# Ninth gather of each group of 32 destinations from 112 partitions in place of 128, and a check that counts from where the loaded list begins

## The chip, the cores and the metric

The kernel runs on one core of one Trainium2 chip. The metric is the device time of one execution in microseconds (us); lower is better. The times below come from runs of the same program on the same kind of chip; the rows come from one profiled execution.

## What is computed

Two graph layers over 2500 nodes with 1024 features. The first normalises x, multiplies by four weight matrices (heads), and for each of 80000 edges mixes the projected row of the source node into the destination node with softmax weights. The second multiplies the normalised result by a matrix made of the edges whose two ends are both under 1024. Cut to what matters here:

```python
def _L0_gnn_ref(h, W, a_l, a_r, src, dst):
    z = jnp.einsum('ni,hif->nhf', h, W)
    el = jnp.einsum('nhf,hf->nh', z, a_l)
    er = jnp.einsum('nhf,hf->nh', z, a_r)
    e = jax.nn.leaky_relu(el[src] + er[dst], NEG_SLOPE)
    m = jax.ops.segment_max(e, dst, num_segments=N)
    ex = jnp.exp(e - m[dst])
    s = jax.ops.segment_sum(ex, dst, num_segments=N)
    alpha = ex / s[dst]
    out = jax.ops.segment_sum(alpha[:, :, None] * z[src], dst, num_segments=N)
    return out.reshape(N, HEADS * OUT_FEAT)

def _L1_gnn_ref(x, nnz_weight, bias, edge_index):
    row, col = (edge_index[0], edge_index[1])
    W = jnp.zeros((OUTDIM, INDIM), dtype=nnz_weight.dtype).at[row, col].add(nnz_weight)
    return x @ W.T + bias

edge_index = jnp.stack([src, dst])
x = x + _L0_gnn_ref(jnp.maximum(_layernorm(x), 0.0), W, a_l, a_r, src, dst)
x = x + _L1_gnn_ref(jnp.maximum(_layernorm(x), 0.0), edge_weight, bias, edge_index)
```

The edges are drawn at random and then sorted by dst, so the edges of 32 neighbouring destinations lie in one run of the list, some 1024 of them.

## The kernel before

**Two stages.** The first (up to about 269 us) normalises 20 tiles of 128 nodes, projects them on TensorE and stores each projected row (1032 fp32 words, 4128 bytes) to a table `zrows` in HBM. The second goes over 79 groups ("windows", q = 0 to 78) of `SUB` = 32 destinations, four windows to a block of 128 nodes, and attends; beside it, the second layer's matrix is built in the first blocks, and its products are made for blocks that are done.

**A window.** VectorE finds, in the first stage, where the edges of each window begin in the sorted list (`find_starts`). GpSimd then loads for every window the `WIN` = 1152 edges from there on (or the last 1152 of the list, where fewer are left) in three indirect loads (L479), and they are turned so that edge number i of a window stands at chunk i // 128, partition i % 128: `C` = 9 chunks. From window 2 on an edge that is not of the window's own 32 destinations gets `FARSRC` added to its source, so that its index is out of the bounds of `zrows` and its row is not moved.

**The gathers.** `gather` (L507 to L519, on GpSimd) issues nine indirect DMAs for a window, one a chunk, each 128 indices, one for a partition, into `rows[:, sl, c, :]`. `rows` has two slots, and window q takes slot q % 2, so a gather waits until TensorE is through with the same chunk of window q - 2 (`rows_used`, L514), and the first of a window waits until VectorE has written its indices (`idx_ready`, L512). Each gather raises a semaphore of its third of the chunks (`gathered`), by 16. The last window (`ENDQ`, 4 destinations) issues its last two chunks alone.

**The window's work.** VectorE waits for all nine chunks (`scores`, first work L824), makes the logits, writes the next indices (`take_idx`, L788), spreads the probabilities over 32 columns (`weigh`, L842) and prepares the next window (L793 to L805). TensorE (`attend`, L1534) multiplies the spread probabilities of 128 edges by the 128 gathered rows, 16 products a chunk, and always over all 128 partitions: places that belong to no edge of the window have probability zero there.

**The check.** `check_starts` (L667 to L684, on VectorE, in the first stage) takes the difference between each window's beginning and the next one's, and its largest must be at most 1152. With the other conditions it makes `flag`, which every engine reads: it chooses this path, or a general one that goes over the whole edge list for every window.

Of the kernel before, what the change touches and what calls it, by code (L numbers as in the profile page):

```python
# [6 lines left out]
ALU, ACT, AX = mybir.AluOpType, mybir.ActivationFunctionType, mybir.AxisListType  # L7

P = 128
N, D, E = 2500, 1024, 80000  # L10
# [6 lines left out]
NSUB = TILES * SPB  # L17
C = 9
WIN = C * P
GROUPS = 3  # L20
GCH = C // GROUPS
COLS = E // P
# [9 lines left out]
ENDQ = -(-N // SUB) - 1  # L32
# [39 lines left out]
def gnn_kernel(nc, x, src, dst, edge_weight, W, a_l, a_r, bias, out):  # L72
    with ExitStack() as ctx:
        def sb(name, shape, dt=FP32):
            return ctx.enter_context(nc.sbuf_tensor(name, shape, dt))

        def sem(name):
            return ctx.enter_context(nc.semaphore(name))


        zrows = nc.dram_tensor("zrows", [N, ROW], FP32).ap()
# [3 lines left out]
        rows = sb("rows", [P, 2, C, ROW])  # L85
# [40 lines left out]

        slots = [stage_w[0:NSUB, i * WIN:(i + 1) * WIN] for i in range(4)]
        dst_i, src_i, w_f = slots[0].bitcast(I32), slots[1].bitcast(I32), work[0:NWSUB, 0:WIN]
        dst_f, src_f = slots[2:]
# [25 lines left out]
        idxr = sb("idxr", [P, 2, C], U32)  # L155
# [29 lines left out]
        ge = sb("ge", [P, NSUB])  # L185
        notge = sb("notge", [P, NSUB])
        pick = sb("pick", [P, NSUB])
        starts_f = sb("starts_f", [1, NSUB + 1])
        diff = sb("diff", [1, NSUB + 8])
# [87 lines left out]
        gather_turn = sem("gather_turn")  # L277
        gathered = [[sem(f"gathered{i}_{g}") for g in range(GROUPS)] for i in range(2)]
        er_diag_ready = sem("er_diag_ready")
# [59 lines left out]
        def _(sp):  # L339
# [98 lines left out]
            with sp.Else():  # L438
                for sl in range(2):
                    for g in range(GROUPS):  # L440
                        sp.wait_ge(gathered[sl][g], 16 * GCH)
# [9 lines left out]
        def _(pool):  # L451
            step = Chain(pool, pool_done)
# [19 lines left out]

            last_start = pool.to_reg(E - WIN)
            pool.wait_ge(starts_ready, 1)
# [32 lines left out]
            def gather(q, s, reuse, start=0):  # L507
                sl = s % 2
                for c in range(start, C):
                    if c == start:  # L510
                        pool.wait_ge(idx_ready, q + 1)
                        pool.sem_inc(gather_turn, 1)  # L512
                    if reuse:
                        pool.wait_ge(rows_used, C * (q - 2) + c + 1)  # L514
                        pool.sem_inc(gather_turn, 1)
                    pool.indirect_dma_start(rows[:, sl, c, :], None, zrows[:, :],  # L516
                                            bass.IndirectOffsetOnAxis(ap=idxr[:, sl, c:c + 1], axis=0),
                                            bounds_check=limit, oob_is_err=False
                                            ).then_inc(gathered[sl][c // GCH], 16)  # L519

            for s in range(2):
                gather(s, s, False)
            fit = fits(pool)
            with pool.If(fit):
                for s in range(2, SPB):
                    gather(s, s, True)
                with pool.Fori(1, TILES - 1) as b:
                    for s in range(SPB):
                        gather(SPB * b + s, s, True)
                for q in range(SPB * (TILES - 1), ENDQ):  # L530
                    gather(q, q % SPB, True)
                gather(ENDQ, ENDQ % SPB, True, C - ENDC)
# [18 lines left out]
        def _(v):  # L551
            step = Chain(v, dve_done)
# [97 lines left out]
            def find_starts():  # L650
# [12 lines left out]
                v.wait_ge(counts_ready, 1)  # L663
                nc.vector.tensor_scalar(start_u[0:NSUB, :], cnt[0:NSUB, 2:3], float(E - WIN), None, ALU.min
                                        ).then_inc(starts_ready, 1)

            def check_starts():  # L667

                v.wait_ge(counts_turned, 1)
                counts = turn[0:1, 200:200 + NSUB]  # L670
                step.link(nc.vector.tensor_copy(starts_f[0:1, 0:NSUB], counts))
                step.link(nc.vector.memset(starts_f[0:1, NSUB:NSUB + 1], float(E)))
                step.link(nc.vector.tensor_tensor(diff[0:1, 0:NSUB], starts_f[0:1, 1:NSUB + 1], starts_f[0:1, 0:NSUB],
                                                  ALU.subtract))
                step.link(nc.vector.reduce_max(diff[0:1, NSUB:NSUB + 1], diff[0:1, 0:NSUB], AX.X))
                step.link(nc.vector.tensor_scalar(diff[0:1, NSUB + 1:NSUB + 2], turn[0:1, 300:301], 0.0, None,
                                                  ALU.is_equal))
                step.link(nc.vector.scalar_tensor_tensor(diff[0:1, NSUB + 2:NSUB + 3], diff[0:1, NSUB:NSUB + 1],
                                                         float(WIN), diff[0:1, NSUB + 1:NSUB + 2],
                                                         ALU.is_le, ALU.mult))  # L680
                nc.vector.scalar_tensor_tensor(diff[0:1, NSUB + 2:NSUB + 3], diff[0:1, ENDQ:ENDQ + 1],
                                               float(ENDC * P), diff[0:1, NSUB + 2:NSUB + 3], ALU.is_le, ALU.mult
                                               ).then_inc(starts_checked, 1)
                v.wait_ge(starts_checked, 1)  # L684
# [19 lines left out]

            z_pair(1, (find_picks, find_starts))
            z_pair(2, (check_starts, lambda: None))
            outer, n0 = step, step.n
            with v.Fori(3, TILES // 2 - 1) as g:
                step = Chain(v, dve_done, n0 + (g - 3) * PAIR_LINKS)
                z_pair(g)  # L710
                assert step.n == PAIR_LINKS, step.n
            step = outer
# [62 lines left out]
            def build_lows(q, first=False):  # L775

                if not first:
                    v.wait_ge(picks_used, GROUPS * q)
                step.link(nc.vector.tensor_tensor(
# [36 lines left out]
            def scores(b, s, end=False):  # L816

                q, sl = SPB * b + s, s % 2
                if end:
                    v.wait_ge(gathered[sl][GROUPS - 1], 16 * (GCH * (2 * b + s // 2) + ENDC))  # L820
                else:
                    for g in range(GROUPS):
                        v.wait_ge(gathered[sl][g], 16 * GCH * (2 * b + s // 2 + 1))
# [903 lines left out]
```

## Time and profile before

| | us |
|---|---|
| median of 3 runs | 1276.61 |
| lowest and highest | 1272.98, 1280.44 |
| the profiled execution | 1277.24 |
| its span, first to last instruction | 1275.4 |
| first gather issued, last gather issued | 269.5, 1222.3 |

Read it so. The span has three parts: 269 us of projection, 953 us from the first gather to the last, and 53 us of tail. In the middle part five engines and the 16 DMA engines work beside each other, two windows deep. Busy times are of the instruction alone; on GpSimd the 0.30 us between two gathers are its sequencer's, and count as idle. The DMA share is the mean over 16 engines of the time in which packets were on their way; the records of one engine's packets can overlap a little, so that the share can go slightly over 1.

### The profile page before, as it was taken

Reading aid. Unit: us, or ns where it says so; the run is one execution under the profiler, and the core shown is the slowest. Engines: PE = TensorE matmul, PEld = TensorE weight load, DVE = VectorE, ACT = ScalarE, POOL = GpSimd, SP = SyncE. Lnnn points to the kernel's source line nnn. Section 1 sums busy time; section 2 is a strip of 40 time slices with the busy share of each in tenths; the row PEclk is TensorE's granted clock in tenths of the full one; section 3 lists DMA queues with packets and bytes.
Section 4 is the critical chain, followed back from the end, with each engine's and each line's share of the span. In section 5 each row is a group of like instructions: output and inputs, shape, how many; then the busy total and the mean of one; then the engine's idle time right before and its main releaser. Section 6 shows DMA issues by size and latency. Waiting matters only on the chain.

```text
span 1275.4 us, 39445 instructions
## 1 busy us (share of the span) xinstructions
PE 1025.5 (80%) x15186; PEld 781.4 (61%) x15186; DVE 1077.3 (84%) x2515; ACT 512.8 (40%) x961; POOL 723.7 (57%) x728
## 2 busy tenths in 40 slices
PE   5999999927778877877875668889889879886686
PEld 2444444516667666666765557777777767775575
DVE  6888888759898988998986889999999999988783
ACT  4323222207677776776772232322223232222230
POOL 1010000047777767777677777777777777777720
PEclk9999999968899988989889789999999999988898
DMA  7222222159999999999999999999999999999940
GB/s 257 84 95 99 99 83 75 51 221 388 369 379 380 345 368 372 363 381 359 355 399 352 383 365 392 372 384 401 360 377 409 376 380 397 363 404 384 379 170 29
DMA packets 120145, 389.08 MB, mean 305 GB/s; under 512 B 22877, under 2 KB 26973, under 8 KB 120080
## 3 DMA queue, kind: packets, MB, share of 16 engines
q0 software_dynamic: 101616, 332.67, 68.8%
q1 hardware_dynamic: 18464, 55.52, 11.8%
q8 instruction: 43, 0.70, 0.2%
q14 instruction: 22, 0.18, 0.0%
HBM read 403.63 MB, written 24.75 MB: 336 GB/s over the span
## 4 chain that ended last, share of the span: by engine, by line
DVE 47%; PE 18%; DMA 16%; issue 13%; POOL 4%; DVEq 1%; ACT 0%; POOLq 0%; ACTq 0%
DMA rows<-zrows,idxr 15%; PE acc L1534 8%; DVE work L842 7%; PE acc L1424 4%; DVE work L797 4%; DVE er_e L801 4%; PE acc L1507 4%; POOL rows L516 4%; DVE stats L556 3%; DVE work L600 2%; DVE rs L572 2%; DVE hT_lo L592 2%; PE tb L1424 2%; DVE osum L614 2%; DVE rs L573 1%
## 5 line engine op out<-in xcount | busy, mean ns | idle before, releaser
L516 POOL DMA_INDIRECT rows<-zrows,idxr x704 | 715.0, 1016 | 435.3 <-DMA zrows<-osum 196.5
L1534 PE MATMUL acc<-rows,work 128*32 128x257 bf16 (+1 forms) x11264 | 358.4, 289 | 120.6 <-DVE work L842 114.7
L1534 PEld LDWEIGHTS acc<-rows,work 128*32 128x32 bf16 x11264 | 316.7, 102 | 164.4 <-DVE work L842 88.5
L1507 PE MATMUL acc<-work 128*128 128x256 f32 x576 | 163.0, 448 | 70.7 <-DVE work L782 70.7
L1253 ACT ACTIVATE turn<-logit 128x36 f32<-128x36 f32 x79 | 16.1, 204 | 503.3 <-DVE logit L827 503.3
L842 DVE TENSOR_TENSOR work<-work,turn 128x768 bf16<-128x768 bf16 x235 | 210.2, 949 | 4.3 <-DVE turn L836 0.2
L1424 PE MATMUL acc<-rows,hT_hi 128*128 128x512 bf16 x640 | 194.9, 387 | 9.2 <-DVE er_t L600 3.4
L1507 PEld LDWEIGHTS acc<-work 128*128 128x128 f32 x576 | 128.3, 228 | 105.6 <-DVE work L782 83.4
L1263 ACT ACTIVATE osum<-acc,rden 32x256 f32<-32x256 f32 x316 | 147.1, 465 | 18.7 <-DVE rden L853 13.2
L1306 ACT ACTIVATE work<-iota_w,w_code 128x256 f32<-128x256 f16 x288 | 124.5, 495 | 2.3 <-PE acc L1507 1.5
L1424 PE MATMUL acc<-rows,hT_lo 128*128 128x512 bf16 x320 | 123.3, 385 | 0.0
L1424 PEld LDWEIGHTS acc<-rows,hT_hi 128*128 128x128 bf16 x640 | 62.0, 99 | 86.4 <-issue 5.9
L797 DVE TENSOR_TENSOR work<-work,small 128x1152 f32<-128x1152 bf16 x79 | 107.0, 1355 | 6.8 <-PE small L1554 1.9
L801 DVE TENSOR_REDUCE er_e<-work 128x36 f32<-128x1152 f32 x79 | 106.9, 1353 | 2.7
L1424 PE MATMUL tb<-w_hi,hT_hi 128*128 128x256 bf16 x384 | 106.5, 277 | 3.1 <-DVE hT_lo L908 3.1
L1424 PE MATMUL tb<-w_lo,hT_hi 128*128 128x256 bf16 x384 | 106.2, 277 | 0.0
L1424 PE MATMUL tb<-w_hi,hT_lo 128*128 128x256 bf16 x384 | 106.2, 277 | 0.0
L1310 ACT ACTIVATE work<-work,ones 128x768 f32<-128x768 f32 x96 | 89.8, 936 | 3.1
L600 DVE CUSTOM_DVE_ANT_0 work<-acc,work 128x256 f32<-128x256 f32 x160 | 67.9, 424 | 5.5
L824 DVE TENSOR_TENSOR logit<-er_e,rows 128x36 f32<-128x36 f32 x79 | 15.4, 196 | 66.2 <-DMA rows<-zrows,idxr 60.3
L1424 PE MATMUL acc<-w_hi,hT_hi 128*128 128x256 bf16 x256 | 69.9, 273 | 0.0
L1424 PE MATMUL acc<-w_lo,hT_hi 128*128 128x256 bf16 x256 | 69.8, 273 | 0.0
(163 smaller groups left out, 1203.1 us busy)
## 6 DMA issues: line engine op xcount, KB each, us to landing
xt<-in_x SPq DMA_DIRECT2D x29, 512.0 KB, 3.7
rows<-zrows,idxr POOLq DMA_INDIRECT x704
zrows<-osum SPq DMA_DIRECT2D x19, 516.0 KB, 2.9
out<-yo SPq DMA_DIRECT2D x11, 512.0 KB
yo<-in_x SPq DMA_DIRECT2D x9, 512.0 KB
rows<-in_L_gnn_W SPq DMA_DIRECT2D x8, 512.0 KB, 8.9
x_d<-xt SPq DMA_DIRECT2D x8, 512.0 KB
xd<-x_d SPq DMA_DIRECT2D x8, 512.0 KB, 7.0
```

The lines of the kernel that those rows point to most:

```text
L516: pool.indirect_dma_start(rows[:, sl, c, :], None, zrows[:, :], bass.IndirectOffsetOnAxis(ap=idxr[:, sl, c:c + 1], axis=0), bounds_check=l ...
L556: step.link(nc.vector.bn_stats(stats[:, 6 * j:6 * j + 6], xs[:, 512 * j:512 * j + 512]))
L600: ins = nc.vector.tensor_tensor_reduce(out=junk[:, 0:F], in0=acc[slot][:, h * F:(h + 1) * F], in1=vec[:, h * F:(h + 1) * F], scale=1.0, sc ...
L797: nc.vector.tensor_tensor(expand, half.unsqueeze(2).to_broadcast([P, C, HEADS, SUB]), er_p[:, :, s, :].unsqueeze(1).to_broadcast([P, C, HE ...
L801: step.link(nc.vector.tensor_reduce(er_e[:, :, :].rearrange("p c h -> p (c h)"), expand.rearrange("p c h d -> p (c h) d"), AX.X, ALU.add))
L842: nc.vector.tensor_tensor(spread[s % 2][:, cs], hot[s % 2][:, cs].unsqueeze(2).to_broadcast([P, GCH, 2 * HEADS, SUB]), prob_x[:, cs, :].un ...
L1263: ins = nc.scalar.activation(osum[0][SUB * s:SUB * (s + 1), h * F:(h + 1) * F], at[part, :], ACT.Copy, scale=rden[part, 2 * (s % 2) + 1:2 ...
L1306: nc.scalar.activation(codes[:, c, :], iota_w[:, :], ACT.Abs, bias=w_code[:, bass.ds(q * C + c, 1)], scale=-1.0).then_inc(codes_marked, 1)
L1310: nc.scalar.activation(part, part, ACT.Relu, bias=ones[:, 0:1], scale=-1.0).then_inc(codes_ready, 1)
L1424: ins = mm(to, a, w[:, k, cols], start=(n == 0), stop=(n == 3 * KD - 1))
L1507: ins = mm(acc[0][:, HIGH * s:HIGH * (s + 1)], lows[:, c, :], codes[:, c, :], start=(c == 0), stop=(c == C - 1))
L1534: ins = mm(at[SUB * h:SUB * (h + 1), 0:n], spread[sl][:, c, 2 * h + t, :], z[:, z0:z0 + n], start=(c == start and t == 0 and lo == 0), sto ...
```

## The change

`TOP` = 112 and `FITS` = 8 x 128 + 112 = 1136 are new. The gather of the ninth chunk (c = 8) takes 112 indices and writes 112 partitions for the windows 2 to 77; the two first windows, whose rows are the first to fill the slots, and the last window's two gathers stay at 128. The check now takes each window's end less the place where its loaded list begins (the smaller of its own beginning and E - 1152), over the windows 0 to 77, and asks that the largest be at most 1136 rather than 1152; that is two small VectorE instructions more. Nothing else differs.

```diff
+TOP = 112
+FITS = (C - 1) * P + TOP
@@ gather
-                    pool.indirect_dma_start(rows[:, sl, c, :], None, zrows[:, :],
-                                            bass.IndirectOffsetOnAxis(ap=idxr[:, sl, c:c + 1], axis=0),
+                    n = TOP if c == C - 1 and reuse and not start else P
+                    pool.indirect_dma_start(rows[0:n, sl, c, :], None, zrows[:, :],
+                                            bass.IndirectOffsetOnAxis(ap=idxr[0:n, sl, c:c + 1], axis=0),
@@ check_starts
-                step.link(nc.vector.reduce_max(diff[0:1, NSUB:NSUB + 1], diff[0:1, 0:NSUB], AX.X))
+                step.link(nc.vector.tensor_scalar(ge[0:1, :], starts_f[0:1, 0:NSUB], float(E - WIN), None, ALU.min))
+                step.link(nc.vector.tensor_tensor(ge[0:1, :], starts_f[0:1, 1:NSUB + 1], ge[0:1, :], ALU.subtract))
+                step.link(nc.vector.reduce_max(diff[0:1, NSUB:NSUB + 1], ge[0:1, 0:ENDQ], AX.X))
@@
-                                                         float(WIN), diff[0:1, NSUB + 1:NSUB + 2],
+                                                         float(FITS), diff[0:1, NSUB + 1:NSUB + 2],
```

On VectorE, the check before (after it the next tile's statistics follow; `starts_f` holds the beginnings, `diff` the differences):

```order
L671 COPY starts_f<-turn 1x80
L672 MEMSET starts_f 1x1
L673 TENSOR_TENSOR diff<-starts_f 1x80
L675 TENSOR_REDUCE diff<-diff 1x1
L676 TENSOR_SCALAR diff<-turn 1x1
L678 SCALAR_TENSOR_TENSOR diff<-diff 1x1
L681 SCALAR_TENSOR_TENSOR diff<-diff 1x1
L556 BN_STATS stats<-xt 128x6 x2
```

The same place now (lines are three further on, and `ge` is a scratch tile):

```order
L674 COPY starts_f<-turn 1x80
L675 MEMSET starts_f 1x1
L676 TENSOR_TENSOR diff<-starts_f 1x80
L678 TENSOR_SCALAR ge<-starts_f 1x80
L679 TENSOR_TENSOR ge<-starts_f,ge 1x80
L680 TENSOR_REDUCE diff<-ge 1x1
L681 TENSOR_SCALAR diff<-turn 1x1
L683 SCALAR_TENSOR_TENSOR diff<-diff 1x1
L686 SCALAR_TENSOR_TENSOR diff<-diff 1x1
L559 BN_STATS stats<-xt 128x6 x2
```

Two instructions stand between the beginnings and the reduction that did not. No instruction of another engine is moved, and on GpSimd the ninth gather has another size in its place.

## Rows read from the trace of the kernel before

**Rows 1.** The page: busy us, share of span, instructions of each engine.
```profile
PE 1025.5 (80%) x15186; PEld 781.4 (61%) x15186; DVE 1077.3 (84%) x2515; ACT 512.8 (40%) x961; POOL 723.7 (57%) x728
```

**Rows 2.** Windows view: stretch, busy us of each engine, clock, DMA share, GB/s.
```profile
core 0: us, PE busy (x) PEld busy (x) DVE busy (x) ACT busy (x) POOL busy (x), PEclk, DMA share, GB/s
300.00:400.00 100.00, 81.30 (x1454) 67.90 (x1455) 90.30 (x156) 76.49 (x150) 74.36 (x76) 0.93 0.99 372
...
600.00:700.00 100.00, 75.49 (x1297) 62.68 (x1295) 82.41 (x150) 59.88 (x118) 73.40 (x74) 0.88 0.97 370
...
900.00:1000.00 100.00, 86.83 (x1580) 74.67 (x1584) 91.78 (x210) 26.50 (x54) 75.52 (x73) 0.94 1.00 382
...
1100.00:1222.00 122.00, 92.11 (x1874) 77.79 (x1865) 100.97 (x215) 26.35 (x58) 92.05 (x91) 0.90 1.00 383
```

**Rows 3.** DMA view, 700 to 1222 us: packets, MB, share of 16 engines.
```profile
DMA packets 60591, 200.07 MB, mean 383 GB/s; under 512 B 12168, under 2 KB 12168, under 8 KB 60564
...
q0 software_dynamic: 55668, 181.86, 91.1%
q1 hardware_dynamic: 4896, 17.83, 8.9%
```

**Rows 4.** The page, whole span: DMA queues, and packets by size.
```profile
DMA packets 120145, 389.08 MB, mean 305 GB/s; under 512 B 22877, under 2 KB 26973, under 8 KB 120080
...
q0 software_dynamic: 101616, 332.67, 68.8%
```

**Rows 5.** GpSimd's gathers by line: duration ns min/median/max, first and last start.
```profile
L516 POOL DMA_INDIRECT rows<-zrows,idxr x704: 984/990/2004, 269.5 to 1222.3; - x176
```

**Rows 6.** Timeline of GpSimd: a steady stretch (start us, us).
```profile
829.28 0.99 POOL L516 DMA_INDIRECT rows<-zrows,idxr  x1 [0.30 <-PE acc L1534]
830.57 0.99 POOL L516 DMA_INDIRECT rows<-zrows,idxr  x1 [0.30 <-issue]
831.87 1.53 POOL L516 DMA_INDIRECT rows<-zrows,idxr  x1 [0.30 <-issue]
```

**Rows 7.** Waits of GpSimd from 700 to 1222 us: us, times, longest.
```profile
POOL rows L516 <- issue: 77.3, 252, 0.6
POOL rows L516 <- PE acc L1534: 41.4, 107, 2.3
POOL rows L516 <- DVE idxr L788: 7.6, 25, 0.3
```

**Rows 8.** Waits of VectorE, whole span: the longest.
```profile
DVE logit L824 <- DMA rows<-zrows,idxr: 60.3, 31, 7.8
```

**Rows 9.** The edge loads by line: 80, 80 and 32 partitions, duration ns.
```profile
L479 POOL DMA_INDIRECT rows<-in_dst,start_u x1: 1131/1131/1131, 63.5 to 63.5; - x1
L479 POOL DMA_INDIRECT rows<-in_src,start_u x1: 954/954/954, 64.9 to 64.9; - x1
L479 POOL DMA_INDIRECT work<-in_edge_weight,start_u x1: 911/911/911, 66.2 to 66.2; - x1
```

**Rows 10.** DMA view, 65 to 69.9 us: packets of the edge loads.
```profile
DMA packets 241, 0.89 MB, mean 182 GB/s; under 512 B 48, under 2 KB 48, under 8 KB 240
...
q0 software_dynamic: 240, 0.88, 70.9%
```

**Rows 11.** Lines by form: the check's instructions, busy us, mean ns.
```profile
L671 DVE COPY starts_f<-turn 1x80 f32<-1x80 f32 x1 | 0.2, 229 | 0.1
L673 DVE TENSOR_TENSOR diff<-starts_f 1x80 f32<-1x80 f32 x1 | 0.2, 229 | 0.0
```

**Rows 12.** Windows view of the first stage from 60 us on.
```profile
60.00:269.00 209.00, 197.03 (x985) 96.97 (x983) 173.58 (x618) 56.19 (x72) 5.28 (x5) 0.98 0.24 83
```

## Prediction

> **What bounds the kernel now.** I read the shares first. VectorE is the busiest engine over the span, at 84% [rows 1], and the gathers run from 269.5 to 1222.3 us [rows 5], three quarters of the time, so the question is what sets the pace of that stretch: 953 us for 78 full windows, 12.2 us each. The windows view answers it. From 900 us on the 16 DMA engines stand at a mean share of 1.00, VectorE at 0.92, TensorE at 0.87, GpSimd at 0.76 [rows 2]. In the earlier parts the DMA share is 0.97 to 0.99 and VectorE at 0.82 to 0.90. GpSimd is nearer to full than its busy share says: a gather is 0.99 us and 0.30 us of its sequencer, 1.29 us apart when nothing holds it back [rows 6]. From 700 to 1222 us it was idle for 126.3 us before 384 gathers [rows 7]; 384 x 0.30 is 115 of these, so real waiting is some 11 us of 522. Two things are therefore nearly full, the transfers and GpSimd, and VectorE stands idle for a gathered row 60.3 us in all [rows 8].
>
> Next, is it the DMA engines' mean or the fullest of them? From 700 to 1222 us the gathers' queue moved 181.86 MB [rows 3], which is 44,055 rows of 4128 bytes, 2753 an engine. Its share of 91.1% of 522 us is 475.5 us an engine; the packets under 512 B, 760 an engine at some 0.01 us, take about 7 of them, and 468 us / 2753 gives 0.170 us a row. The records overlap slightly (the shares of rows 3 sum to just over 100%), so this is the upper side of a row's price. The work is not even over the engines. A full chunk gives each engine 8 rows, but the ninth chunk holds only the edges past 1024. From the reference's own draw of dst: of the windows 2 to 77, 38 have more than 1024 edges, they hold 1042 rows in ninth chunks, and these stand in the lowest partitions. Who moves them is in the packet records: chained by time (one packet starts as the last of its engine ends), one engine's share of a partly filled gather is most often four rows and then four skipped ones, 56 of the 122 such shares that can be followed; if an engine had eight neighbouring partitions, some 12 would be expected. So neighbouring partitions go in fours. I take a first engine with partitions 0 to 3 and one more group of four some way up; counted over the draw with that group at 32, it carries 191 rows of ninth chunks, and in all 5055 rows where the mean is 4870, 3.8% more. A mean share of 1.00 with overlap then means that the first engine never rests in the second half. The Trainium skill ("DMA: Bandwidth & Descriptors", The descriptor swizzle) gives engine 0 the partitions 0 to 3 and 32 to 35 of a 128-partition transfer; the groups of four in this trace agree, and the place of the second group no row here shows (without it the first engine would have 145).
>
> **The change, part by part.** Its own time is 1277.24 us for the profiled execution, 0.6 us over the median 1276.61.
>
> *Does it take the same path?* The check's new largest value, from the same draw, is 1122 edges, for window 77, whose list begins at 78848, 1027; both under 1136. The path is the same.
>
> *Two VectorE instructions in the check.* Neighbours with the same 80 elements on one partition are 0.229 us [rows 11], so 2 x 0.229 = 0.46 us. They lie in the first stage, where TensorE is busy 197.03 of 209 us and VectorE 173.58 [rows 12]: TensorE is the cover, and the flag is read only at its end. Counted at 0; 0.5 us if the cover were gone.
>
> *GpSimd's instruction for 76 ninth gathers.* No 112 is in the trace. The nearest rows are 0.990 us for 128 partitions [rows 5], 0.954 for 80 and 0.911 for 32 [rows 9] (1.131 is the first such instruction, 58 us after anything else on the engine). That is 0.75 to 0.9 ns a partition, so 16 fewer save 12 to 14 ns, 1.0 us in all. The other end, a cold 1.131 each time, would cost 0.14 x 76 = 10.7 us; I take the saving, since two of the three odd sizes lie on the line. While the first DMA engine sets the pace this is hidden: 0 in the sum, 1.0 us if GpSimd sets it.
>
> *Skipped rows.* An index out of bounds costs a packet under 512 B. 704 gathers x 128 are 90,112 indices, of which 332.67 MB / 4128 make some 80,400 rows with the edge loads left aside; the rest, 9,700, and 16 x 704 semaphore packets are near the 22,877 small ones [rows 4]. With 112 indices, 1216 skipped packets vanish, one an engine for each ninth gather: 76 x 0.01 = 0.8 us. The bytes moved do not change: places past 1136 never belonged to a window.
>
> *The sharing of the ninth chunk.* This is the term that decides. A transfer of 112 partitions gives each engine 112 / 16 = 7. That an odd size still uses all engines the edge loads show: 240 packets are 80 + 80 + 32 rows and 48 for semaphores, 16 a transfer, and all three spread [rows 10]. Which seven the trace does not tell, and it decides, since only the lowest partitions hold rows. Bounds: (a) seven neighbours, partitions 0 to 6 to the first engine: counted over the draw it carries 240 rows instead of 191, +49, x 0.170 = +8.3 us; (b) every 16th partition: 85 rows instead of 191, -106 x 0.170 = -18.0 us; (c) groups kept as they are: 0. I take (a), the plain division of 112 neighbours by 16; groups of four, which rule 128, do not divide 7. By the Trainium skill (the same page, Why a DMA increments its semaphore by 16 and not by 1) some direct copies of other sizes get a run of ceil(partitions/16) on each engine, 100 partitions on engines 0 to 14; by that rule the sum is (a), and no row here shows it for an indirect one.
>
> Of the +49, 30 fall to windows 36 to 77, where the DMA share is 1.00: 5.1 us in full. The other 19 fall to the first part, share 0.97 to 0.99, where the first engine has slack in some windows: I count half of 3.2, 1.6. The first engine also loses 49 + 76 = 125 skipped packets, -1.2 us. Sum: 5.1 + 1.6 - 1.2 + 0 + 0 = +5.5 us. The profiled execution would be 1282.7, the median 1282.1 us, +0.43%.
>
> **The rivals.**
>
> *Even spread (b).* The first engine falls to the mean, and 18 us of transfer time leave the chain. But GpSimd is next: it has 11 us of real waiting in 700 to 1222 [rows 7], and perhaps 10 in the rest; its 1.0 us counts here. 10 to 15 us faster, about 1265. For it: nothing in the rows speaks against it but the fours of 128. Against it: neighbouring partitions share an engine in every gather seen.
>
> *No change of load (c), or the extra rows are absorbed.* Sharing goes by partition number whatever the size, or GpSimd at 98% is the true pace and the first engine has 1% in hand. Then what is left is -0.8 to -1.8 us, or up to +3: 1275 to 1279.5. For it: GpSimd is as near to full as the DMA, and VectorE waits for rows only 60 us.
>
> *Slower, outright.* As (a), but the first engine is the pace in every window, and the nine chunks' wait (L824) ends with its last packet. The full +8.3 and a window's uneven steps on top: a window of 7 or more extra edges has three more rows there, 0.5 us, in 30 windows, 15 us if those of them that gain back (over 35 edges) have nothing to give. 1284.5 to 1290. It decides from the point at which the first engine has no slack before 700 us.
>
> *It doesn't do what it says.* If the check failed, the general path would run; two passes of 125 steps a window, with five gathers each at 1.29 us, are over 100 ms. The counts exclude it but for an error of mine: 0.01. A slow form of the 112 instruction on GpSimd, +10.7: 0.03.
>
> **How the numbers follow.** A difference of 0.5%, 6.4 us, is about what a measurement of this kernel can tell from no change. Forecast (1279.5 to 1284.5): 0.42. Outright slower: 0.17. No change of load or absorbed: 0.26. Even spread: 0.11. The two of the last paragraph: 0.04. The forecast's case lies over 1283.0 for about a third of its chance. Slower: 0.14 + 0.17 + 0.04 = 0.35. Faster: 0.11 and a little of the third case, 0.13. Same: 0.52. The range leaves out the even spread but its edge, and the ends: 1270 to 1288.
>
> **What the profile after would show.** The small packets fall by 1216 to about 21,660, bytes the same [rows 4]. GpSimd's shortest gathers go from 0.984 us to some 0.97. The gathers' stretch grows from 953 to about 958 us, the DMA's mean share from 900 us on falls by about 0.01 while VectorE's wait at L824 grows past 60 us by some 5. First stage and tail stay. If instead the stretch shrinks by over 5 us with a higher rate of transfer, it was (b); if the small packets fall and all else stays, (c). What would make it wrong: a first engine that isn't the fullest, another division of 112, or a pace that GpSimd sets.

## The result, and the profile after

The kernel got slower, by 1.2%: 1291.95 us median (1288.67 to 1293.56, 4 runs) against 1275.76 us (4 runs), a ratio of 1.0119, 95% interval [1.0099, 1.0140]. The forecast was 1282.1 us, and its range ended at 1288. The sign of its likeliest case was right, the size was a third.

The page of the kernel after: busy times, then packets by size and the gathers' queue, then the two lines that wait for or issue gathers.

```profile
PE 1028.0 (80%) x15166; PEld 783.9 (61%) x15186; DVE 1077.6 (84%) x2517; ACT 512.4 (40%) x961; POOL 726.9 (56%) x728
...
DMA packets 118929, 389.08 MB, mean 302 GB/s; under 512 B 21661, under 2 KB 25757, under 8 KB 118864
...
q0 software_dynamic: 100400, 332.67, 69.0%
...
L519 POOL DMA_INDIRECT rows<-zrows,idxr x704 | 718.1, 1020 | 444.0 <-DMA zrows<-osum 197.8
...
L829 DVE TENSOR_TENSOR logit<-er_e,rows 128x36 f32<-128x36 f32 x79 | 15.5, 196 | 76.5 <-DMA rows<-zrows,idxr 70.8
```

The work is the same [rows 1]. Exactly 1216 packets under 512 B are gone and not a byte [rows 4]. VectorE waits 70.8 us for rows, 60.3 before [rows 8].

Its gathers by line, durations in ns and first and last start; and the windows view of the stretches of rows 2, and of the first stage:

```profile
L519 POOL DMA_INDIRECT rows<-zrows,idxr x704: 986/991/1948, 270.4 to 1233.7; - x176
```

```profile
core 0: us, PE busy (x) PEld busy (x) DVE busy (x) ACT busy (x) POOL busy (x), PEclk, DMA share, GB/s
60.00:269.00 209.00, 193.44 (x967) 96.70 (x981) 173.39 (x616) 56.17 (x72) 5.28 (x5) 0.99 0.24 83
...
900.00:1000.00 100.00, 85.14 (x1552) 72.85 (x1553) 88.75 (x203) 25.82 (x52) 74.26 (x71) 0.93 0.99 371
...
1100.00:1222.00 122.00, 91.09 (x1776) 75.25 (x1773) 99.15 (x215) 27.64 (x59) 91.91 (x91) 0.90 1.00 373
```

The stretch from the first to the last gather is 963.3 us where it was 952.8 [rows 5]: 10.5 of the 14.2 us of span are there, 0.9 lie ahead of it and 2.8 in the tail. GpSimd's shortest gather is 986 ns, not the 970 that I wanted from fewer partitions. The most telling line is 1100 to 1222 us: the DMA share is 1.00 as before, and the rate is 373 GB/s where it was 383 [rows 2]. The engines are as busy and move less. Had the first engine been the pace alone, the others would have rested and the share have fallen. So packets got slower, which no part of my sum had. The 100 or 122 us of one line are few windows; over 700 to 1222 us as a whole the difference is smaller and goes the same way, 378 GB/s for 383 [rows 3] and 91.5% of the engines' time for 91.1%:

```profile
DMA packets 59200, 197.41 MB, mean 378 GB/s; under 512 B 11423, under 2 KB 11423, under 8 KB 59173
...
q0 software_dynamic: 54409, 179.68, 91.5%
```

The packet records, counted from 290 us on, show which packets. "Slow" is a 4128-byte row that took 170 to 350 ns, and the last column is their time over 160 ns each, divided by 16 engines:

| kernel | slow rows | over 160 ns, us an engine |
|---|---|---|
| before | 3.1% | 9.2 |
| after | 6.7% | 23.7 |

The slow rows number some 2430 before and 5310 after, 2880 more.

The records also show how 112 are shared. They can be chained by time (one packet starts as the last of its engine ends), so far as the links can be followed, and one engine's share of a gather then shows its rows and skipped packets. Shares that move nothing have eight skipped packets 234 times and seven 21 times in the kernel before; after, eight 26 times and seven 246 times. Shares of four rows and four skipped packets, 42 before, are 2 now. If an engine took every 16th partition, shares of one row and six skipped packets would be common (196 over the draw), and none is among those followed. Seven neighbouring partitions go to one engine, case (a).

### The profile page after: what moved, and what is told of

Same layout as the page of the kernel before. It is cut to its first block, busy times and chain, and to the rows that moved or that the text cites. A ratio compares the mean times of both kernels' runs of the same rounds, so it can differ in the third digit from the quotient of the medians.

```text
span 1289.6 us, 39427 instructions
## 1 busy us (share of the span) xinstructions
PE 1028.0 (80%) x15166; PEld 783.9 (61%) x15186; DVE 1077.6 (84%) x2517; ACT 512.4 (40%) x961; POOL 726.9 (56%) x728
## 4 chain that ended last, share of the span: by engine, by line
DVE 47%; DMA 18%; issue 14%; PE 13%; POOL 5%; ACT 1%; DVEq 1%; POOLq 0%; ACTq 0%
DMA rows<-zrows,idxr 16%; DVE work L847 7%; PE acc L1539 5%; POOL rows L519 5%; PE acc L1512 4%; DVE work L802 4%; DVE er_e L806 4%; DVE stats L559 3%; PE acc L1429 3%; DVE work L603 2%; DVE rs L575 2%; DVE hT_lo L595 2%; DVE osum L617 2%; DVE rs L576 1%; DVE work L784 1%
## 5 line engine op out<-in xcount | busy, mean ns | idle before, releaser
L1539 PE MATMUL acc<-rows,work 128*32 128x257 bf16 (+1 forms) x11264 | 366.3, 293 | 126.6 <-DVE work L847 120.4
L1539 PEld LDWEIGHTS acc<-rows,work 128*32 128x32 bf16 x11264 | 320.3, 103 | 174.8 <-DVE work L847 92.0
L1429 PE MATMUL acc<-rows,hT_hi 128*128 128x512 bf16 x620 | 189.2, 385 | 14.2 <-DVE er_t L603 8.0
L829 DVE TENSOR_TENSOR logit<-er_e,rows 128x36 f32<-128x36 f32 x79 | 15.5, 196 | 76.5 <-DMA rows<-zrows,idxr 70.8
L1429 PE MATMUL acc<-w_hi,hT_hi 128*128 128x256 bf16 x256 | 69.9, 273 | 0.0
```

Of the source, the lines that this page charges most:

```text
L1429: ins = mm(to, a, w[:, k, cols], start=(n == 0), stop=(n == 3 * KD - 1))
L1539: ins = mm(at[SUB * h:SUB * (h + 1), 0:n], spread[sl][:, c, 2 * h + t, :], z[:, z0:z0 + n], start=(c == start and t == 0 and lo == 0), sto ...
```

## The experiments

Throughout, a *crossing* row is one of a ninth gather whose DMA engine is not the one that moves rows to the same partition in a gather of 128. I count them over the reference's edges, from window 2 on. The usual engine of a partition goes by groups of four, with the group 32 further on at the same engine. The change has 847.

The packet records of two kernels below show that the second group stands 32 further on. With gathers of 128 in which partitions 0 to 63 are always fetched, 134 of the shares followed are of eight skipped packets and 9 of four rows and four skipped ones; with partitions 0 to 111 it is 10 and 121. This is the rule of the Trainium skill that the prediction named.

Three theories stand against each other in what follows. L (load) says that the change costs what the fullest engine carries more. X (crossing) says that crossing rows slow the packets. S (size) says that a gather of another size costs something of its own.

### Which half of the change: check or gather

The first has the new check with every gather left at 128:

```diff
-                    n = TOP if c == C - 1 and reuse and not start else P
+                    n = P
```

> The new check alone, every gather at 128 partitions. Both theories: two VectorE instructions of 0.23 us in the first stage, under TensorE's work: 0 to +0.5 us against the kernel before (1276 us). If more than 2 us come with it, both theories of the gather are too large by that.

Measured: ratio 0.9998 [0.9983, 1.0014]. The check costs nothing that can be measured. Its two added instructions took about as long as their neighbours [rows 11]; in the kernel after, by form:

```profile
L678 DVE TENSOR_SCALAR ge<-starts_f 1x80 f32<-1x80 f32 x1 | 0.2, 189 | 0.0
...
L679 DVE TENSOR_TENSOR ge<-starts_f,ge 1x80 f32<-1x80 f32 x1 | 0.2, 230 | 0.0
```

The second has the gathers of 112 and the old check.

> The ninth gathers at 112 partitions with the old check. Both theories: all of the change's +16 us, 1291 to 1293 us. If it stays at 1276, the check is the cause.

Measured: 1292.91 us, ratio 1.0150 [1.0134, 1.0165]. The gathers are the whole of it.

### Load on the fullest engine

Both kernels are the one before, with one partition of the ninth chunk put back into bounds in every window, right after the out-of-bounds marks are added to the indices (32 in the first, 96 in the second):

```diff
+            ninth, late = (t.rearrange("p (q c) -> p q c", c=C)[32:33, 2:ENDQ, C - 1]
+                           for t in (idx[:, 0:NSUB * C], far))
+            step.link(nc.vector.tensor_tensor(ninth, ninth, late, ALU.subtract))
```

> The kernel before with partition 32 of the ninth chunk always fetched (a row that is in no window gets weight zero, so nothing of the result changes): 64 rows more in all, each on an engine's own group of four. Theory L (load: the change costs what the fullest engine carries more, 49 rows): if partition 32 belongs to the first engine, as in The descriptor swizzle of the Trainium skill's page DMA: Bandwidth & Descriptors, this is 64 rows on the fullest engine and no odd sharing, and must cost 64/49 of the change's +16 us, some +20 us. Theory X (crossing: rows whose engine is not the one that otherwise serves those partitions make packets of both slow, in the change 847 rows): no row crosses here, only the load at 0.17 us a row, +8 to +11 us, with no more packets over 170 ns than before.

Measured: ratio 1.0018 [1.0004, 1.0031], 2.3 us, and 2.9% slow rows. L's 20 us fall, and the 8 to 11 us that X gave for the load fall too.

> The kernel before with partition 96 of the ninth chunk always fetched: 75 rows more in all, on one of the engines that carry the fewest (4827 where the fullest has 5055). Theory L and theory X: 0 to +1 us, since the fullest engine gets nothing. If it costs as much as the kernel with partition 32, the pace is set by the sum of the rows and not by the fullest engine.

Measured: ratio 1.0015 [1.0002, 1.0029]. The two can't be told apart, so 64 rows on the first engine cost about as much as 75 on a light one, and neither costs 10.9 us. The term on which my sum stood is refuted: the first engine is not the pace before.

The next kernel takes the unevenness away. It is the one before with the edges of the eighth and ninth chunk permuted on GpSimd in the first stage, dst, src and weight alike, so that the engines get them in turn:

```diff
+                step.link(nc.gpsimd.tensor_copy(
+                    to.rearrange("q (h y r) -> q h y r", h=2, y=16), frm.rearrange("q (r y h) -> q h y r", r=4, y=16)))
```

> Gathers of 128 as before, with the edges of the eighth and ninth chunk placed so that the sixteen engines get them in turn, each in its own groups of four: no crossing, and the fullest engine has 4910 rows where before had 5055 (mean 4870). Theory L: 145 rows fewer, 10 to 15 us faster, then GpSimd's pace. Theory X, after the kernel with partition 32 cost under 3 us: the fullest engine isn't the pace, so 0 to 3 us faster.

Measured: ratio 0.9988 [0.9972, 1.0004]. 145 rows fewer on the first engine are worth at most 3.6 us, where the prediction's price gives 24.7. It is also the only version without anything left out that might beat the one before, and that is not shown.

### Crossing rows, at full strength

Here partitions 0 to 111 of the ninth chunk are fetched in every window, by gathers of 128 and by gathers of 112. The rows are the same, and the 112 form is the evener, by 76 rows on the fullest engine.

> The kernel before, with partitions 0 to 111 of the ninth chunk fetched in every window (rows of no window get weight zero): 85,396 rows after window 1 in place of 77,926, +467 an engine, fullest engine 5472. It is the base for the next kernel. At 0.17 us a row +79 us on the mean, some 1350 us, all theories.

> The same rows fetched, by gathers of 112 partitions: seven an engine, the fullest engine 5396 where the 128 form has 5472. Theory L (load of the fullest engine): 76 rows fewer there, at 0.17 us up to 13 us FASTER than the 128 form. Theory X (crossing: a row on another engine than the one that otherwise serves its partitions slows packets): 7448 such rows where the change has 847, so far slower than the 128 form; in proportion +140 us, and if each crossing counts less when the engines are more evenly late, still +40 at least. Theory S (any gather of a size other than 128 costs a fixed 0.21 us, 16 us / 76): +16 us, as in the change.

Measured: 1297.42 us with 128 (ratio 1.0168 [1.0142, 1.0194]) and 1463.26 us with 112 (1.1451 [1.1410, 1.1493]). The same rows cost 166 us more when seven neighbours go to an engine. The 1350 us expected of the 128 form are far too many; why is taken up below. Stretch 700 to 1100 us of the windows and the DMA view, first of the 128 form, then of the 112 form:

```profile
700.00:1100.00 400.00, 320.89 (x6004) 275.23 (x6008) 350.71 (x804) 100.86 (x205) 295.31 (x286) 0.93 1.02 406
```

```profile
DMA packets 45174, 162.30 MB, mean 406 GB/s; under 512 B 5883, under 2 KB 5883, under 8 KB 45155
...
q0 software_dynamic: 41267, 147.87, 93.0%
```

```profile
700.00:1100.00 400.00, 277.12 (x4816) 229.62 (x4804) 288.16 (x643) 96.71 (x196) 244.90 (x241) 0.85 1.03 335
```

```profile
DMA packets 36931, 133.91 MB, mean 335 GB/s; under 512 B 4528, under 2 KB 4528, under 8 KB 36910
...
q0 software_dynamic: 33883, 122.58, 95.0%
```

Time of the queue an engine over rows an engine (small packets left in) is 372 us / 2239 = 0.166 us with 128 and 380 us / 1856 = 0.205 us with 112. Slow rows are 2.3% and 40.4%. At nearly the same share the rate is 406 and 335 GB/s. The slow rows of the 112 form are some 34,900, and its ninth gathers hold 8512 rows, so most of them belong to gathers of 128. VectorE's wait for rows over the whole span grows by 180 us, where the run grows by 166. It stands here first of the 128 form, then of the 112 form:

```profile
DVE logit L827 <- DMA rows<-zrows,idxr: 78.9, 54, 8.1
```

```profile
DVE logit L829 <- DMA rows<-zrows,idxr: 259.4, 77, 8.3
```

TensorE's granted clock is lower as well, 0.85 against 0.93 in the stretch above, but VectorE's added wait is for rows and not for TensorE.

The 128 form also shows where the slack before was. It moves 467 rows an engine more than the kernel before and takes 21 us more, not 79, and its rows are faster than before, 0.166 against 0.173 us. For that stretch before, the queue and the share are:

```profile
core 0: us, PE busy (x) PEld busy (x) DVE busy (x) ACT busy (x) POOL busy (x), PEclk, DMA share, GB/s
700.00:1100.00 400.00, 329.51 (x6140) 283.53 (x6144) 363.46 (x837) 104.21 (x211) 303.92 (x293) 0.93 1.00 383
```

```profile
q0 software_dynamic: 42406, 138.87, 90.9%
```

In the packet records, rows of over 350 ns hold 43.9 us an engine over 160 ns each in the kernel before, and 16.2 us in the 128 form, in which more rows wait to be moved. So a share of 1.00 holds time in which a packet is open and its engine not at its rate.

### Crossing rows without a load

The indices of the ninth chunk are all set out of bounds, with gathers of 128 and of 112; 1045 rows are left out, the 1042 of the expectation and three of window 77, whose list begins 41 edges early.

```diff
+            ninth = idx[:, 0:NSUB * C].rearrange("p (q c) -> p q c", c=C)[:, 2:ENDQ, C - 1]
+            step.link(nc.vector.memset(ninth, float(FARSRC)))
```

> Left out: the edges past the 1024th of a window (every index of the ninth chunk is out of bounds; the gather of 128 is still issued). 1042 rows fewer. After the kernels with more rows cost so little, I expect the transfers not to set the pace: 0 to 4 us faster than before, 1271 to 1275. If the transfers set it, 65 rows an engine at 0.17 us, 11 us faster.

Measured: ratio 0.9982 [0.9970, 0.9995]. All the rows of the ninth chunk are worth 2.3 us.

> Left out as in the kernel before it: the ninth chunk's rows; its gathers have 112 partitions. Theory X (the cost of the change is in rows that cross to another engine): no row is there to cross, so within 1 us of the 128 form, or 1 us faster for GpSimd's 13 ns a gather. Theory S (a gather of another size costs something of its own): slower than the 128 form, by up to 16 us.

Measured: ratio 1.0008 [0.9993, 1.0023]. Between the forms of 112 and 128 themselves, twelve runs of each, the difference is 3.3 us (95%: 1.4 to 5.2). So the size itself has a small cost, of which theory X says nothing; what it consists of is open, and 16 us it is not. Slow rows are 3.1% and VectorE waits 56.1 us for rows, against 3.0% and 55.3 us with 128: without rows to cross, packets are as fast as before. The 1216 skipped packets that went save nothing that shows.

### Crossing with an even load, and with four neighbours

In the next kernel the gathers are the change's, and the ninth chunk's edges stand so that the sixteen sevens get them in turn.

> Ninth gathers at 112 partitions, but the edges of the ninth chunk stand so that the sixteen engines get them in turn (edge j at partition 7*(j mod 16) + j//16): the fullest engine has 4949 rows where the change has 5104 and the kernel before 5055. Theory L: 106 rows fewer than before, up to 18 us faster than before until GpSimd's pace ends it, so 1262 to 1275. Theory X: 855 crossing rows, as many as the change, so 1285 to 1292, or a little less because two engines no longer cross at once in one group of four. Theory S: 1291.

Measured: 1284.19 us, ratio 1.0064 [1.0044, 1.0085]. 855 crossing rows, evenly spread, and the new size cost 8.2 us; the same permutation idea with gathers of 128 cost nothing. Theory X had 1285 to 1292 us or a little less, L 1262 to 1275. Slow rows are 6.9%, as in the change. The rest of the change's cost, some 8 us, would then go with their standing together: there the rows of most windows are on the first two engines of the last gather, for which VectorE waits. That reading of the rest is argued, not shown.

The 64-partition pair has four neighbours an engine, so that each group of four has one engine alone. The groups of partitions 32 to 63 are then moved by engines 8 to 15, where a gather of 128 has engines 0 to 7.

```diff
+TOP = 64
...
-                    pool.indirect_dma_start(rows[:, sl, c, :], None, zrows[:, :],
+                    n = TOP if c == C - 1 and reuse and not start else P
+                    pool.indirect_dma_start(rows[0:n, sl, c, :], None, zrows[:, :],
```

> Left out: edges past the 1088th of a window (some 80). Ninth gathers of 64 partitions, all 64 fetched in every window: four neighbours an engine, so every group of four has one engine alone, but for engines 8 to 15 it is a group that another engine serves in gathers of 128 (2432 rows of that kind; their two groups of four, 32 partitions apart, then belong to two engines). Theory Xg (slow packets come where two engines work in one group of four): no slow packets, and so within 5 us of the kernel with partitions 0 to 111 fetched less its rows, 1285 to 1292. Theory Xp (they come where two engines write one port, that is partitions p to p+3 and p+32 to p+35 together, as The port swizzle in the Trainium skill's page SBUF - State Buffer has it): 2432 rows at some 0.3 us over 16 engines, +45 us, 1325 to 1345, with over 10% of packets past 170 ns.

Measured: 1415.27 us, ratio 1.1123 [1.1075, 1.1171], and 21.5% slow rows. Groups of four kept whole do not help; Xg falls. Xp named the right side and too little (1325 to 1345 us).

> Gathers of 128 with partitions 0 to 63 of the ninth chunk fetched in every window: the rows of the 64-partition kernel, each on the engine that always serves its group. The load is as uneven as it gets: 5472 rows on each of the first engines, 5114 in the mean. Theory X (the cost is in crossing rows): no crossing, so no more packets past 170 ns than before, and near the kernel with partitions 0 to 111 fetched, whose fullest engine is the same: 1285 to 1297. Theory L (uneven load): the 64-partition form is evener (5168) and measured 1415, so this one would be slower still, over 1420.

Measured: 1298.22 us, ratio 1.0183 [1.0155, 1.0211], 2.2% slow rows. This is the sharpest pair. The gathers of 128 put 304 rows more on the fullest engine, fetch the 77 rows that the 64 form leaves out, and are 117 us faster. The time is 1 us over theory X's range. Uneven load is not what costs. The two ran on two chips, on which the kernel before took 1275.84 and 1275.19 us. Stretch 700 to 1100 us of the windows view, first of the 128 form, then of the 64 form:

```profile
700.00:1100.00 400.00, 325.01 (x6037) 278.89 (x6040) 351.77 (x805) 100.85 (x205) 295.62 (x286) 0.92 1.01 391
```

```profile
700.00:1100.00 400.00, 292.67 (x5213) 245.15 (x5215) 311.12 (x701) 101.86 (x206) 261.61 (x258) 0.86 1.00 348
```

The last one changes the change's own size to 96, six neighbours an engine:

> Left out: edges past the 1120th of a window (2 edges). Ninth gathers of 96 partitions: six neighbours an engine, 832 crossing rows where the change has 847; the first engine has 19 rows more than before, where the change has 49. Theory X: nearly the change's cost, +12 to +18 us. Theory L: 19/49 of it, +6 us.

Measured: ratio 1.0100 [1.0075, 1.0126], 12.8 us. The load theory's 6 us lies under the interval (9.6 to 16), and the 12.8 us are in X's 12 to 18.

Set beside each other, the packet records and the spans of the same profiled executions give this. The middle column is how much more time over 160 ns the rows took, all rows counted, in us an engine:

| pair | rows' time over 160 ns, more | span, more us |
|---|---|---|
| 0 to 111 fetched, 112 against 128 | 172.4 | 173.6 |
| 0 to 63 fetched, 64 against 128 | 116.2 | 109.9 |
| the change against before | 13.5 | 14.2 |
| evenly spread, 112 against 128 | 12.2 | 9.2 |
| gathers of 96 against before | 12.2 | 5.0 |

In the two large pairs the slower packets are the whole difference. In the small ones the two agree only roughly, since one execution differs from the next by several us.

### What sets the pace before

In this one the ninth gather of windows 2 to 77 is not issued, and VectorE's wait counts eight:

```diff
-                for c in range(start, C):
+                for c in range(start, C - 1 if reuse and not start else C):
```

> Left out: the edges past the 1024th of a window, and the ninth gather itself for windows 2 to 77 (eight gathers a window). Theory G (GpSimd's issue, 1.29 us a gather, is what sets the pace before): against the form with an empty ninth gather up to 76 x 1.29 = 98 us faster, until VectorE's 11.3 us a window ends it; so 1210 to 1240. If VectorE's and TensorE's own chain sets the pace, under 10 us faster.

Measured: 1252.30 us, ratio 0.9817 [0.9797, 0.9838]. Against the form with an empty ninth gather that is 21 us for 98 us of GpSimd's time. It is faster than theory "VectorE and TensorE" allowed, and slower than theory G. From 700 to 1100 us its line is:

```profile
700.00:1100.00 400.00, 332.96 (x6316) 288.37 (x6311) 368.56 (x844) 105.38 (x213) 272.14 (x263) 0.96 1.00 381
```

VectorE goes from 363.46 to 368.56 of 400 us and GpSimd from 303.92 to 272.14. Before, GpSimd's gathers with 0.30 us between two of them fill 392 of 400 us, so its issue is nearly full as well as the transfers, and VectorE stands at 91%: several things hold that kernel at once. With eight gathers GpSimd fills 351 us and VectorE 92%; what holds that kernel most is not shown.

## Why the prediction was wrong, point by point

**The same path, the check, the bytes, the small packets.** Right. 1216 small packets went, the check is at 0.9998.

**GpSimd's instruction at 112.** Its shortest is 986 ns against 984, so the 1.0 us of saving isn't there in the minimum; the shorter times of 80 and 32 partitions did not carry over. It was counted at 0 in the sum.

**The sharing of 112.** Right: seven neighbours an engine, now seen in the packet records. The Trainium skill ("DMA: Bandwidth & Descriptors", Why a DMA increments its semaphore by 16 and not by 1) has such runs of neighbours for some direct copies, and these gathers, which are indirect, agree.

**"The first engine never rests in the second half."** This is the step that failed. I made it from a mean DMA share of 1.00 and a count of rows. The share was real, but it was not fullness: 64 rows more on that engine cost 2.3 us and not 10.9, 145 fewer at most 3.6 and not 24.7, and 467 more on every engine 21 and not 79. By the 2.3 us for 64 rows, the terms 5.1 and 1.6 us for 49 extra rows are, as an estimate, near 2 us together.

**The term that was missing.** The sum had nothing for a change in the price of a row. A new size does not only count rows anew, it also sends rows to partitions by another engine than the other eight gathers of the window do, and these run at the same time. Slow rows then rise, and not among the crossing rows alone: 847 rows cross in the change, and 2880 more are slow. The slow rows' time over 160 ns went from 9.2 to 23.7 us an engine. That +14.5 us is of the size of the whole cost, and the cost grows with the crossing rows: 847 in the change and 16 us, 7448 and 166 us, both some 20 ns of time a row; 2432 in the 64 form and 117 us, 48 ns a row. Some 3 of the 16 us may be the size itself, as in the kernels with an empty ninth chunk. The Trainium skill ("SBUF — State Buffer", Door 1: The DMA port swizzle) has partitions 0 to 3 and 32 to 35 on one port, and so on in fours that lie 32 apart. The Trainium skill ("DMA: Bandwidth & Descriptors", The descriptor swizzle) has each engine of a 128-partition transfer write one port. The 64 form, in which just this pairing is broken, agrees. That the port is the place where packets wait no run here isolates; what is shown is that rows moved by an engine other than their partitions' usual one slow the transfers.

**The rivals.** "Slower, outright" (1284.5 to 1290 us) had the right side and the wrong reason: its price was load as well. "No change of load or absorbed" was partly true, in that load is absorbed. The even spread (b) was built as a kernel of gathers of 128, and brought nothing, so its 10 to 15 us rested on the same wrong price as the forecast. My sign for the profile, a DMA share that falls by 0.01 from 900 us on, half came: 0.99 from 900 to 1000 us, 1.00 after. The one that I did not name, the rate at a given share, is what moved.

## What to carry to other kernels

Don't shrink one indirect DMA of a series below 128 partitions to save packets that carry no rows: 1216 fewer skipped indices saved nothing here, and the new size broke the sharing in which no two DMA engines serve the same partitions. If a chunk is partly empty, keep the full size and mark the rest out of bounds. A gather that is not issued at all is another matter: leaving out 76 of them saved 21 us. And read a DMA share of 1.00 with its GB/s: whether the engines are full is told by adding rows, not by the share.

## What was not expected of the hardware

- Two kernels with a DMA share of 1.00 and 1.02 in the same stretch moved 383 and 406 GB/s, with rows at 0.173 and 0.166 us.
- The same rows fetched with gathers of 112 rather than 128 partitions took 1463 rather than 1297 us, and nearly the same rows with 64 rather than 128, 1415 rather than 1298.
- Left open: why a crossing row costs 48 ns in the 64 form and some 20 in the 112 form, the 8 us between the change and its evenly spread form, and the 3.3 us that the size 112 costs without any row.
